# First attention: the copy of the output bank's low rows moved ahead of the negated maxima in odd steps

## The chip, the cores and the metric

The kernel is one program for one core of a Trainium2 chip. It runs a whole stack of four sublayers in a single launch. The metric is the device time in microseconds (us); lower is better. TensorE is called PE here, VectorE DVE, ScalarE ACT, GpSimd POOL, and the DMA queue that SyncE feeds SP. Of each time several executions are made and the median is given; the profile is one further execution.

## The reference

Four sublayers work on x of shape (4, 512, 512), each followed by a residual and a layer norm:

```python
x = _layernorm(x + _L0_attn_ref(x, W_qkv, W_out, s))
x = _layernorm(x + _L0_ffn_ref(x, lut, gate_idx, up_idx, down_idx))
x = _layernorm(x + _L1_attn_ref(x, W_Q, W_K, W_V, W_O))
x = _layernorm(x + _L1_ffn_ref(x, w_gate_up, w_proj))
```

The change touches only the first attention: 32 query heads in 8 groups of 4, one key and value head for each group, head size 64, rotary embedding of q and k, and a sink logit per head:

```python
attn = jnp.einsum('bqhmd,bkhd->bhmqk', q, k) * sm_scale
attn = jnp.where(mask, -jnp.inf, attn)
w = softmax(concat([attn, sink]), axis=-1)[..., :-1]
out = jnp.einsum('bhmqk,bkhd->bqhmd', w, v).reshape(B, L, NQ * HD)
return out @ W_out
```

The masked keys are those of a window of 128 positions up to the query's own.

## The kernel before

All arithmetic is single precision, made on PE from pairs: each operand is split into a high part (rounded to the format that PE multiplies) and the remainder, the low part, and the products are summed in PSUM. The split of a tile takes a cast on ACT (high) and a subtraction on DVE or POOL (low).

The first attention (trace up to about 1375 us of 2612.5) is written as 32 units, one for each group g and batch b. A unit has 4 heads and 8 steps, two for each head. The steps are numbered 0 to 7 here, by `st` in the code. In a step, each engine runs its own hand-written program; the order of the work on an engine is the order of its code, and semaphores alone tie the engines together. There are three stages of a head in flight at once:

- PE computes two score tiles into two of the four banks of S (`scores`); DVE takes the row maxima of both (`maximum`, L800, into `b_mx`).
- One step later ACT turns the maxima into the negated bias (`negated_maximum`: L660 writes `b_over`, L663 writes `b_nm`, 128x2 each) and takes two exponentials out of S (`exponentials`, L677, into `b_probs`). After every second step L682 does the sink (`b_es`).
- Three steps after the scores, PE transposes the probabilities into the two banks of T (L445), ACT casts them (L708, `b_pT_hi`), DVE subtracts (L849, `b_pT_lo`), and PE multiplies with the values into O (L462). Steps 3, 4 do head 0, steps 5, 6 head 1, steps 7, 0 head 2, steps 1, 2 head 3. So O is complete at the end of each even step.

V is stored as high and low columns side by side, 64 and 64. So O holds a head's output as two halves: rows 0 to 63 and rows 64 to 127, which must be added. In each odd step, ACT copies rows 64 to 127 out of the bank (`low_half`, L645; `low_half_first`, L649, once) into one half of `b_o32`, and DVE adds rows 0 to 63 of the bank (`add_halves`, L813). In the trace `b_o32` is printed as `b_o`. Head 0 and 2 use rows 0 to 63 of `b_o32`, heads 1 and 3 rows 64 to 127. The copy that stands in step 5 belongs to head 0, in step 7 to head 1, in step 1 to head 2 of the unit before, in step 3 to head 3 of the unit before.

The copy waits for two things: `av_done` (PE's last product into O, in the step before) and `o_lo` (POOL has read `b_o32` of the previous pair, L533). The maxima wait for `mx_done` (DVE's L800 of the step before).

Around this, a unit makes its queries and keys: PE projects into bank M (L324), ACT copies M out (L631, `rope_evacuate`), DVE shuffles (L828), POOL does the rotary arithmetic (L504, L505, L508), ACT casts (L637, `rope_split`, in steps 1, 3 and 6), POOL subtracts (L512). In bank M also go the output projection (L83 to L85), which DVE adds to x (L823, `add_output`), and the transposed reciprocals of the denominators (L337, `transpose_spread`, in steps 3 and 7). In step 7 L337 waits for the last L823 that reads M. POOL and DVE also build weights for the next sublayer (L550, L781, L795).

ACT's code for one step, before the change, is: negated maximum; in odd steps the low half; two casts of T; the copies or casts of the step; two exponentials; the cast of a rotated tile.

Of the kernel before, what the change touches and what calls it, by code (L numbers as in the profile page):

```python
# [102 lines left out]
def head_of(s, lag):  # L103

    return (s - lag) // 2


def first_attention(s, xT_hi, xT_lo):
    nc = s.nc
    with ExitStack() as ctx:  # L110
# [512 lines left out]
        def _(act):  # L623
            def rope_evacuate(r, v_read):

                act.wait_ge(rope_m, r + 1)
                if not isinstance(r, int) or r > 0:
                    act.wait_ge(rope_lo, r)
                if v_read is not None:
                    act.wait_ge(v_m, v_read)  # L630
                nc.scalar.copy(rope_x[:], s.M[:]).then_inc(rope_in, 1)  # L631

            def rope_split(r, rows):
                act.wait_ge(rope_r, r + 1)
                if not isinstance(r, int) or r > 0:
                    act.wait_ge(stacked, 64 * r)
                nc.scalar.copy(rope_h[rows, :], rope_x[rows, :]).then_inc(rope_hi, 1)  # L637

            def low_half(g, b, st):
                u = B * g + b  # L640
                head = head_of(st, 5)
                act.wait_ge(av_done, GQ * u + head + 1)
                if head != 0 or not isinstance(u, int) or u > 0:
                    act.wait_ge(o_lo, 2 * u + head // 2)
                nc.scalar.copy(o32[HD * (head % 2):HD * (head % 2 + 1), :], s.O[HD:P, :]).then_inc(o_low, 1)  # L645

            def low_half_first(g, b, st):
                act.wait_ge(av_done, head_of(st, 5) + 1)
                nc.scalar.copy(o32[HD * (head_of(st, 5) % 2):HD * (head_of(st, 5) % 2 + 1), :],  # L649
                               s.O[HD:P, :]).then_inc(o_low, 1)  # L650

            def negated_maximum(g, b, st):

                m = STEPS * (B * g + b) + st - 1
                h, c = divmod(st - 1, 2)
                two = slice(2 * c, 2 * c + 2)
                if st == 1 and b == 0:
                    act.wait_ge(sink_done, g + 1)
                act.wait_ge(mx_done, m + 1)
                nc.scalar.activation(over[:, h % 2, two], mx[:, (st - 1) % 2, :], ACT.Relu,  # L660
                                     bias=nsink_g[:, h % GQ:h % GQ + 1], scale=SCALE).then_inc(over_done, 1)
                act.wait_ge(over_done, m + 1)
                nc.scalar.activation(nm[:, h % 2, two], over[:, h % 2, two], ACT.Identity,  # L663
                                     bias=nsink_g[:, h % GQ:h % GQ + 1], scale=-1.0).then_inc(nm_ready, 1)

            def exponentials(g, b, st, before):
                u = B * g + b
                m = STEPS * u + st - 1
                h, c = divmod(st - 1, 2)
                if c == 0 and (before or h >= 2):  # L670
                    act.wait_ge(t_ready, 4 * (GQ * u + h) - 4)
                if c == 0 and h % 2 == 0 and before:
                    act.wait_ge(den_sum, 2 * u + h // 2 - 1)
                act.wait_ge(nm_ready, m + 1)
                for i in range(2):
                    t = 2 * c + i
                    last = nc.scalar.activation(probs[:, h % 2, t, :], s.S[:, 2 * ((st - 1) % 2) + i, :], ACT.Exp,  # L677
                                                bias=nm[:, h % 2, t:t + 1], scale=SCALE,
                                                accum_out=rs[:, h % GQ, t:t + 1])
                last.then_inc(s_free, 1)  # L680
                if c == 1:
                    nc.scalar.activation(es[:, h % GQ, :], over[:, h % 2, :], ACT.Exp, scale=-1.0).then_inc(es_done, 1)  # L682

            def o_split(pair, p):
                act.wait_ge(o_norm, pair + 1)
                nc.scalar.copy(o[0][:, p, :], o32[:]).then_inc(o_hi, 1)  # L686

            def weight_split(count, part, whi):
                act.wait_ge(raw_in, 16 * count)
                nc.scalar.copy(whi, part).then_inc(raw_hi, 1)  # L690

            def unit(g, b, before, this):
                u = B * g + b
                full, half = slice(0, P), slice(0, HD)
                for st in range(STEPS):
                    late = this if st >= 5 else before
                    if this if st >= 1 else before:
                        negated_maximum(g, b, st)
                    if st % 2 and late:
                        if before or st > 5:  # L700
                            low_half(g, b, st)
                        else:
                            low_half_first(g, b, st)
                    if this if st >= 3 else before:
                        j = STEPS * u + st - 3
                        for i in range(2):
                            act.wait_ge(t_ready, 2 * j + 1 + i)
                            nc.scalar.copy(pT[0][:, i, :], s.T[:, i, :]).then_inc(t_hi, 1)  # L708
                    if st == 0 and before:
                        o_split(2 * u - 2, 0)  # L710
                    if st == 2 and this:
                        rope_evacuate(NBLOCK * u + 3, None)
                    if st == 4 and before:
                        o_split(2 * u - 1, 1)
                    if st == 5 and this:
                        rope_evacuate(NBLOCK * u + 4, u + 2)
                    if this if st >= 1 else before:
                        exponentials(g, b, st, before)
                    if not this:
                        continue  # L720
                    if st == 0:
                        rope_evacuate(NBLOCK * u + 2, None)
                    if st == 1:
                        rope_split(NBLOCK * u + 2, full)
                    if st == 3:
                        rope_split(NBLOCK * u + 3, half)
                    if st == 6:
                        rope_split(NBLOCK * u + 4, full)
                    if st == 7 and b == 0:
                        if before:  # L730
                            act.wait_ge(out_m, QT * u)
                        weight_split(2 * g + 2, raw_o, wo[0][:])
                    if st == 5 and b == 2:
                        act.wait_ge(rope_m, NBLOCK * u + 5)
                        weight_split(2 * g + 3, raw_w[:, :, W_FIRST], wq[0][:, :, W_FIRST])
                    if st == 1 and b == B - 1:
                        act.wait_ge(rope_m, NBLOCK * u + 3)
                        weight_split(2 * g + 3, raw_w[:, :, W_REST], wq[0][:, :, W_REST])
# [25 lines left out]
            for b in range(B):  # L764
                unit(0, b, b > 0, True)
            for g in range(1, NKV):
                for b in range(B):
                    unit(g, b, True, True)
            unit(NKV, 0, True, False)

        @block.vector
# [1384 lines left out]
```

## Time and profile before

| | us |
|---|---|
| median of 3 runs | 2613.84 |
| lowest and highest | 2613.04, 2614.39 |
| the profiled execution: its time | 2614.35 |
| its span | 2612.5 |
| mean granted clock of PE | 0.983 |

| engine | busy us | share |
|---|---|---|
| PE | 2440.9 | 93% |
| DVE | 1967.7 | 75% |
| ACT | 1566.6 | 60% |
| POOL | 1254.2 | 48% |

The share of an engine is an average over sublayers. The first attention is over half of the span, and there PE is busier than on average. The views used below are: the page's summary, busy time in given stretches, the list of waits (which engine sat idle, before what, and whose work ended that), and the timeline of an engine, in which a row gives start, duration, engine, line, operation, tiles, and in brackets how long the engine was idle before it and what released it. Two rows may overlap by about 0.1 us, since an engine starts an instruction while the last one drains.

### The profile page before, as it was taken

What the parts mean: (1) busy time and instruction counts of PE and PEld (TensorE: products, weight loads), DVE (VectorE), ACT (ScalarE), POOL (GpSimd) and SP (SyncE); (2) the same over time, 40 slices, a digit from 0 to 9 for tenths busy, and PEclk for the clock granted to TensorE, in tenths of its full rate; (3) what the DMA queues carried; (4) which work ended last, traced back from release to release, by engine and by line L of the source; (5) the groups of instructions that cost most, each with busy time, mean ns of one, the idle gap of its engine ahead of it and who ended that gap; (6) DMA issues with size and microseconds to landing.
All of it is one profiled execution on the core that took longest, in us unless ns stands there. A gap on an engine that the chain in (4) does not pass through costs nothing. (4 is left out here: it accounts for less than half of the span.)

```text
span 2612.5 us, 37230 instructions
## 1 busy us (share of the span) xinstructions
PE 2440.9 (93%) x12364; PEld 1908.4 (73%) x12364; DVE 1967.7 (75%) x3278; ACT 1566.6 (60%) x3727; POOL 1254.2 (48%) x1088
## 2 busy tenths in 40 slices
PE   6999999999999999999987899997999997999997
PEld 5677777777777777777765677775777785788886
DVE  4888888888888888888876888885677676344544
ACT  4777777777777777777763333333776665433231
POOL 3677776777767777676752201000221111344443
PEclk9999999999999999999998999998999999999999
DMA  4222222222222222222213222212332230200000
GB/s 136 57 54 66 60 60 63 54 59 67 55 65 58 53 67 60 66 57 54 65 45 125 79 80 72 70 52 86 77 77 58 64 73 17 84 14 17 17 1 32
DMA packets 109902, 157.84 MB, mean 60 GB/s; under 512 B 15120, under 2 KB 55568, under 8 KB 109200
## 3 DMA queue, kind: packets, MB, share of 16 engines
q1 hardware_dynamic: 109712, 155.47, 22.1%
q8 instruction: 99, 1.62, 0.3%
q14 instruction: 91, 0.75, 0.1%
HBM read 59.86 MB, written 19.01 MB: 30 GB/s over the span
## 5 line engine op out<-in xcount | busy, mean ns | idle before, releaser
L849 DVE TENSOR_TENSOR b_pT_lo<-T,b_pT_hi 128x512 fp32r<-128x512 f32 x512 | 329.0, 684 | 66.6 <-ACT b_pT_hi L708 64.1
L800 DVE TENSOR_REDUCE b_mx<-S 128x2 f32<-128x1024 f32 x256 | 312.1, 1219 | 56.0 <-PE S L431 56.0
L677 ACT ACTIVATE b_probs<-S,b_nm 128x512 f32<-128x512 f32 x512 | 351.0, 699 | 0.0
L708 ACT CAST b_pT_hi<-T 128x512 fp32r<-128x512 f32 x512 | 274.2, 587 | 40.5 <-PE T L445 37.4
L445 PE MATMUL T<-ident,b_probs 128*128 128x128 f32 x2048 | 269.6, 275 | 21.8 <-ACT b_probs L677 19.1
L445 PEld LDWEIGHTS T<-ident,b_probs 128*128 128x128 f32 x2048 | 234.8, 141 | 75.1 <-ACT b_probs L677 49.2
L462 PE MATMUL O<-b_pT_hi,b_v 128*128 128x512 f32 x512 | 215.0, 420 | 16.1 <-DVE b_pT_lo L849 14.7
L504 POOL TENSOR_TENSOR b_rope_x<-b_rope_x,b_cos 128x512 f32<-128x512 f32 (+1 forms) x97 | 161.7, 1667 | 133.0 <-DVE b_rope_s L828 132.9
L462 PE MATMUL O<-b_pT_lo,b_v 128*128 128x512 f32 x512 | 201.6, 394 | 0.0
L1612 POOL TENSOR_TENSOR e_lo<-wq_sum,e_hi 128x512 fp32r<-128x512 f32 x32 | 42.9, 1339 | 314.4 <-ACT e_hi L1654 314.4
L431 PE MATMUL S<-b_kl,b_qs 128*128 128x512 f32 x512 | 182.2, 437 | 0.0
L324 PE MATMUL M<-xT_hi,b_wq_hi 128*128 128x512 f32 x388 | 161.6, 417 | 7.1 <-POOL b_wq_lo L555 3.8
L424 PE MATMUL S<-b_kh,b_qs 128*128 128x512 f32 x512 | 165.8, 405 | 0.0
L2010 DVE TENSOR_TENSOR f_h<-f_silu,O 128x512 f32<-128x512 f32 x64 | 44.0, 687 | 154.7 <-PE O L1904 125.3
L637 ACT CAST b_rope_h<-b_rope_x 128x512 fp32r<-128x512 f32 (+1 forms) x97 | 60.2, 621 | 167.1 <-POOL b_rope_x L508 167.1
L324 PE MATMUL M<-xT_hi,b_wq_lo 128*128 128x512 f32 x388 | 156.1, 402 | 0.0
L324 PE MATMUL M<-xT_lo,b_wq_hi 128*128 128x512 f32 x388 | 153.8, 396 | 0.0
L462 PEld LDWEIGHTS O<-b_pT_hi,b_v 128*128 128x128 f32 x512 | 96.3, 188 | 72.7 <-DVE b_pT_lo L849 35.2
L512 POOL TENSOR_TENSOR b_rope_l<-b_rope_x,b_rope_h 128x512 fp32r<-128x512 f32 (+1 forms) x97 | 134.8, 1390 | 24.2 <-ACT b_rope_h L637 23.4
L1956 POOL TENSOR_TENSOR f_square<-f_h 128x512 f32<-128x512 f32 x60 | 62.5, 1042 | 163.9 <-DVE f_h L2010 163.9
L533 POOL TENSOR_TENSOR b_o_lo<-b_o,b_o_hi 128x512 fp32r<-128x512 f32 x64 | 84.7, 1324 | 109.8 <-ACT b_o_hi L686 109.8
L508 POOL TENSOR_TENSOR b_rope_x<-b_rope_x,b_rope_s 128x512 f32<-128x512 f32 (+1 forms) x97 | 125.1, 1290 | 15.0 <-POOL b_rope_s L505 0.9
(252 smaller groups left out, 7138.1 us busy)
## 6 DMA issues: line engine op xcount, KB each, us to landing
b_qs<-b_rope_h SPq DMA_DIRECT2D x128, 128.0 KB, 2.3
b_qs<-b_rope_l SPq DMA_DIRECT2D x128, 128.0 KB, 2.3
d_q_raw<-in_w_ternary SPq DMA_DIRECT2D x96, 128.0 KB, 2.2
b_idx<-in_idx SPq DMA_DIRECT2D x33, 260.0 KB, 2.6
b_kh<-b_rope_h SPq DMA_DIRECT2D x66, 128.0 KB, 2.3
b_kl<-b_rope_l SPq DMA_DIRECT2D x66, 128.0 KB, 2.3
w<-b_wsel SPq DMA_DIRECT2D x32, 260.0 KB, 2.0
e_kh<-e_hi SPq DMA_DIRECT2D x64, 128.0 KB, 2.3
```

The source lines that it names most:

```text
L324: ins = nc.tensor.matmul(s.M[:], *products[i], start=i == 0, stop=i == len(products) - 1)
L424: nc.tensor.matmul(s.S[:, bank, :], qs[:, h, P * t:P * (t + 1)], kh[:, b % 2, :], start=True, stop=False)
L431: last = nc.tensor.matmul(s.S[:, bank, :], qs[:, h, P * t:P * (t + 1)], kl[:, b % 2, :], start=False, stop=True)
L445: last = nc.tensor.transpose(s.T[:, i, P * t:P * (t + 1)], probs[:, head % 2, t, P * kt:P * (kt + 1)], s.ident[:])
L462: last = nc.tensor.matmul(s.O[:], v[:, par, 2 * c + i, :], pT[part][:, i, :], start=c + i + part == 0, stop=c + i + part == 3)
L504: nc.gpsimd.tensor_tensor(rope_x[rows, :], rope_x[rows, :], cos[rows, :], ALU.mult).then_inc(rope_cos, 1)
L508: nc.gpsimd.tensor_tensor(rope_x[rows, :], rope_x[rows, :], rope_s[rows, :], ALU.add).then_inc(rope_r, 1)
L512: nc.gpsimd.tensor_tensor(rope_l[rows, :], rope_x[rows, :], rope_h[rows, :].bitcast(F32), ALU.subtract).then_inc(rope_lo, 1)
L677: last = nc.scalar.activation(probs[:, h % 2, t, :], s.S[:, 2 * ((st - 1) % 2) + i, :], ACT.Exp, bias=nm[:, h % 2, t:t + 1], scale=SCALE, ...
L708: nc.scalar.copy(pT[0][:, i, :], s.T[:, i, :]).then_inc(t_hi, 1)
L800: nc.vector.reduce_max(mx[:, st % 2, :], s.S[:, 2 * (st % 2):2 * (st % 2) + 2, :], AX.X).then_inc(mx_done, 1)
L849: nc.vector.tensor_tensor(pT[1][:, i, :], s.T[:, i, :], pT[0][:, i, :].bitcast(F32), ALU.subtract).then_inc(t_lo, 1)
```

## The change

In ACT's program of the first attention, the block that calls `low_half` (or `low_half_first`) is put ahead of the call of `negated_maximum` in the same step. It runs in odd steps. Nothing else is edited: no instruction is added or removed, and each keeps its waits.

```diff
                 for st in range(STEPS):
                     late = this if st >= 5 else before
-                    if this if st >= 1 else before:
-                        negated_maximum(g, b, st)
                     if st % 2 and late:
                         if before or st > 5:
                             low_half(g, b, st)
                         else:
                             low_half_first(g, b, st)
+                    if this if st >= 1 else before:
+                        negated_maximum(g, b, st)
                     if this if st >= 3 else before:
                         j = STEPS * u + st - 3
```

ACT, end of step 6 and step 7 of a unit, before the change. L637 is the cast that ends step 6, L708 the two casts of T in step 7, L677 the exponentials:

```order
55 L637 CAST b_rope_h<-b_rope_x 128x512 [waits b_stacked,b_rope_r]
56 L660 ACTIVATE b_over<-b_mx,b_nsink_g 128x2 [waits b_mx_done]
57 L663 ACTIVATE b_nm<-b_over,b_nsink_g 128x2 [waits b_over_done]
58 L645 COPY b_o32<-O 64x512 [waits b_o_lo,b_av_done]
59 L708 CAST b_pT_hi<-T 128x512 [waits b_t_ready] x2
60 L677 ACTIVATE b_probs,b_rs<-S,b_nm 128x512 [waits b_nm_ready,b_t_ready]
```

The same place after the change:

```order
55 L637 CAST b_rope_h<-b_rope_x 128x512 [waits b_stacked,b_rope_r]
56 L645 COPY b_o32<-O 64x512 [waits b_o_lo,b_av_done]
57 L660 ACTIVATE b_over<-b_mx,b_nsink_g 128x2 [waits b_mx_done]
58 L663 ACTIVATE b_nm<-b_over,b_nsink_g 128x2 [waits b_over_done]
59 L708 CAST b_pT_hi<-T 128x512 [waits b_t_ready] x2
60 L677 ACTIVATE b_probs,b_rs<-S,b_nm 128x512 [waits b_nm_ready,b_t_ready]
```

The copy has moved two places forward, and the two small instructions now stand between it and the casts. The order on PE, DVE, POOL and SP is the same in both kernels. On DVE, in a stretch like the one that follows, the instruction fed by the copy (L813) stands ahead of the subtractions fed by the casts (L849), and these ahead of what comes after:

```order
66 L813 TENSOR_TENSOR b_o32<-O,b_o32 64x512 [waits b_o_low]
67 L849 TENSOR_TENSOR b_pT_lo<-T,b_pT_hi 128x512 [waits b_t_hi] x2
68 L818 TENSOR_TENSOR b_o32<-b_o32,M 128x512 [waits b_o_add,b_rb_m]
69 L800 TENSOR_REDUCE b_mx<-S 128x2 [waits b_s_ready]
70 L781 TENSOR_SCALAR b_bit2<-b_idx 128x520
```

This is step 3 of a unit; here nothing has moved.

## Rows read from the trace of the kernel before

**Rows 1.** Busy time in one unit's stretch: PE, PEld, DVE, ACT, POOL; clock

```profile
693.00:733.84 40.84, 39.84 (x217) 30.66 (x216) 35.66 (x57) 30.77 (x81) 28.16 (x26) 1.00 0.26 66
```

**Rows 2.** Waits, 80 to 1320 us: who, for whom, us in total, times, longest

```profile
ACT b_rope_h L637 <- POOL b_rope_x L508: 155.3, 90, 2.3
...
PEld T L445 <- ACT b_probs L677: 42.9, 60, 1.0
...
DVE b_o L813 <- ACT b_o L645: 27.6, 60, 0.9
...
PE M L337 <- DVE x L823: 9.9, 30, 0.6
```

**Rows 3.** Timeline of ACT, step 7 of one unit

```profile
729.88 0.62 ACT L637 CAST b_rope_h<-b_rope_x 128x512 fp32r<-128x512 f32 x1 [1.94 <-POOL b_rope_x L508]
730.40 0.29 ACT L660 ACTIVATE b_over<-b_mx,b_nsink_g 128x2 f32<-128x2 f32 x1
730.73 0.30 ACT L663 ACTIVATE b_nm<-b_over,b_nsink_g 128x2 f32<-128x2 f32 x1
731.05 0.58 ACT L645 COPY b_o<-O 64x512 f32<-64x512 f32 x1
731.66 1.08 ACT L708 CAST b_pT_hi<-T 128x512 fp32r<-128x512 f32 x2
```

**Rows 4.** Timeline of DVE, the same step

```profile
730.29 0.75 DVE L795 COPY_PREDICATED b_wsel<-b_bit,b_odd 128x520 f32<-128x520 uint16 x1
731.66 0.68 DVE L813 TENSOR_TENSOR b_o<-O,b_o 64x512 f32<-64x512 f32 x1 [0.62 <-ACT b_o L645]
732.38 1.29 DVE L849 TENSOR_TENSOR b_pT_lo<-T,b_pT_hi 128x512 fp32r<-128x512 f32 x2
733.59 0.68 DVE L823 TENSOR_TENSOR x<-x,M 128x512 f32<-128x512 f32 x1
```

**Rows 5.** Timeline of PE, the same step: last product into O, and L337

```profile
730.17 0.39 PE L462 MATMUL O<-b_pT_lo,b_v 128*128 128x512 f32 x1
...
734.32 0.66 PE L337 MATMUL M<-ident,b_spread 128*128 128x128 f32 x4 [0.35 <-DVE x L823]
```

**Rows 6.** Timeline, step 2 and step 5 of the same unit, ACT, DVE and PE

```profile
706.66 0.30 ACT L663 ACTIVATE b_nm<-b_over,b_nsink_g 128x2 f32<-128x2 f32 x1
...
706.87 1.05 ACT L708 CAST b_pT_hi<-T 128x512 fp32r<-128x512 f32 x2
...
707.47 1.29 DVE L849 TENSOR_TENSOR b_pT_lo<-T,b_pT_hi 128x512 fp32r<-128x512 f32 x2 [1.40 <-ACT b_pT_hi L708]
...
721.92 0.70 PE L431 MATMUL S<-b_kl,b_qs 128*128 128x512 f32 x2
...
722.66 1.23 DVE L800 TENSOR_REDUCE b_mx<-S 128x2 f32<-128x1024 f32 x1 [0.43 <-PE S L431]
```

**Rows 7.** Timeline, step 1 of the same unit, ACT and PE

```profile
699.85 0.59 ACT L631 COPY b_rope_x<-M 128x512 f32<-128x512 f32 x1 [1.26 <-PE M L324]
700.33 0.30 ACT L660 ACTIVATE b_over<-b_mx,b_nsink_g 128x2 f32<-128x2 f32 x1
700.34 0.40 PE L462 MATMUL O<-b_pT_lo,b_v 128*128 128x512 f32 x1
...
701.59 1.08 ACT L708 CAST b_pT_hi<-T 128x512 fp32r<-128x512 f32 x2
...
705.82 0.62 ACT L637 CAST b_rope_h<-b_rope_x 128x512 fp32r<-128x512 f32 x1 [1.81 <-POOL b_rope_x L508]
```

**Rows 8.** Timeline, end of step 4 and step 5, POOL, ACT and DVE

```profile
717.66 1.29 POOL L533 TENSOR_TENSOR b_o_lo<-b_o,b_o_hi 128x512 fp32r<-128x512 f32 x1 [0.44 <-ACT b_o_hi L686]
...
718.81 0.21 ACT L682 ACTIVATE b_es<-b_over 128x4 f32<-128x4 f32 x1
...
720.33 0.68 DVE L813 TENSOR_TENSOR b_o<-O,b_o 64x512 f32<-64x512 f32 x1 [0.31 <-ACT b_o L645]
...
720.94 1.29 DVE L849 TENSOR_TENSOR b_pT_lo<-T,b_pT_hi 128x512 fp32r<-128x512 f32 x2
```

## The prediction

> **What bounds the kernel now.** I read the busy time first. In a stretch of exactly one unit PE is busy 39.84 of 40.84 us at a clock of 1.00 [rows 1]. So a unit is PE's own work plus about 1 us of gaps, and only what widens or closes one of those gaps can move the time. There are 32 units, so 0.1 us per unit is about 3 us, and 0.2% of the time (5.2 us, about what a measurement of this kernel can tell from no change) needs 0.17 us per unit.
>
> Next I read the list of waits for PE's gaps [rows 2]. Two matter. PE's loads for the transposes wait for exponentials (60 times, at steps 3 and 5 of each unit). L337 waits for DVE's L823, 30 times, 9.9 us in total, about 0.33 us each: that is the gap in step 7. The largest wait in the list is not PE's at all: ACT's L637 waits for POOL, 155.3 us in 90 times. It is important for another reason. ACT takes its work in order, so a delay ahead of L637 is used up in that wait as long as it is smaller.
>
> **Which gap can the change reach?** The copy stands in steps 1, 3, 5 and 7. The exponentials for which PE waits in steps 3 and 5 are those of steps 2 and 4. Both come on ACT behind an L637 that waits for POOL: 1.81 us in step 1 [rows 7], and 1.7 us in the mean of all 90 such waits (155.3 / 90, [rows 2]). POOL's rotation in its turn hangs on PE's projection through L631 and DVE's shuffle, not on the copy. So the shifts of steps 1 and 3 end in those waits. Step 7 is different: there DVE's order is L813 (fed by the copy), two L849 (fed by the casts), L823, and L823 releases PE [rows 4, 5]. Nothing between absorbs a shift. So the sum is made in step 7.
>
> **Step 7, as it is.** ACT: L660 at 730.40, L663 at 730.73, copy at 731.05, first cast at 731.66 [rows 3]. DVE: idle from 731.04 to 731.66 for the copy, then L813, first L849 at 732.38, L823 at 733.59, ending 734.27; PE's L337 starts at 734.32 [rows 4, 5]. The first L849 stands 0.72 after L813. It could have begun 0.60 after the first cast, that is at 732.26: the 0.60 is the distance in step 2, where L849 waits for the cast and nothing else [rows 6]. So L813 is what sets it now, by 0.12 us.
>
> **Step 7, changed.** The copy may start once O is complete. PE's last product starts at 730.17 and takes 0.39 [rows 5], which makes 730.56. A consumer starts 0.04 behind a modelled end of PE: 721.92 + 0.70 = 722.62 against 722.66 [rows 6]. So the copy starts at 730.60; ACT itself is free at 730.50 [rows 3]. The copy waits 0.1 us for PE that it did not wait before, and L660, L663 and the casts are queued behind it. Then:
> - L813 can start when the copy ends, 730.60 + 0.58 + 0.03 = 731.21, 0.45 earlier than now. By that path the first L849 would start at 731.93.
> - L660 follows 0.61 after the copy starts (the distance copy to cast, 731.05 to 731.66), at 731.21. L663 follows 0.33 later, at 731.54.
> - The cast. Here is the unknown. In a step without the copy, the cast follows L663 by 0.21 [rows 6], overlapping its end. But the copy, which reads O from row 64, follows L663 by 0.32, 0.02 after its end, and the cast behind it also starts only 0.03 after the copy's end [rows 3]; other casts overlap their forerunner by 0.1. So ACT gives up the overlap when the starting row of what it reads changes. In the new order two small instructions that don't read PSUM lie between copy and cast. If the change of row is noticed only between neighbours, the distance is 0.21; if it is noticed by the next reader of PSUM, 0.32. In the old order the copy itself was held after two such small instructions, behind an earlier PSUM reader that started at row 0, so I take 0.32.
> - Cast at 731.54 + 0.32 = 731.86, against 731.66 now: 0.20 later. First L849 at 731.86 + 0.60 = 732.46, against 732.38: **0.08 us later**. The gain of 0.45 us for L813 is real but it stops at the cast, which has become what L849 waits for.
>
> The other ends of that unknown: with 0.21 for the cast, L849 starts at 732.35, 0.03 earlier. If ACT also overlaps L660 with the copy (0.48 instead of 0.61, the distance L631 to L660 in step 1 [rows 7]), it is 732.22, 0.16 earlier. Upwards the rows offer nothing more than 0.08 here.
>
> DVE shows the same kind of loss, and there it goes by rows of the tile: L849 stands 0.72 behind L813 in step 7, where L813 writes rows 64 to 127, but 0.61 behind it in step 5, where it writes rows 0 to 63 [rows 4, 8].
>
> The Trainium skill, page "VectorE: DVE Perf Modes", section "Two Vector instructions with no wait between them", says that an instruction is held until all earlier ones have finished if its input starts in another quadrant of 32 partitions than the input that was last read from the same memory. It is stated of VectorE alone; the 0.61 and 0.72 agree with it. Carried over to ScalarE it holds the cast even behind the two small instructions; the sum would be the 0.08 above. Were ScalarE to compare neighbours only, it would be 0.03 the other way.
>
> **Step 1.** The copy waits for PE: 700.34 + 0.40 + 0.04 = 700.78, where L660 stood at 700.33 [rows 7]. The casts come at 700.78 + (0.48 to 0.61) + 0.33 + (0.21 to 0.32), 701.80 to 702.04, which is 0.21 to 0.45 later than 701.59. The delayed casts, L849 and exponentials are covered by ACT's 1.81 us of waiting before L637 [rows 7] and by DVE's 1.40 us before the next L849 [rows 6]. Cost on the path: 0.
>
> **Steps 3 and 5.** In step 3 O is long complete and ACT moves at most 0.14 us; covered by the next wait for POOL. In step 5 the copy's other wait comes close: POOL's L533 ends at 718.95 and ACT is free at 719.02 [rows 8], so it costs nothing by 0.04 to 0.07 us; if POOL were later by 0.5 us, the casts would shift by as much, and PE's products of step 5, which stand behind an output projection, would still not wait. Value 0 for both, in either direction.
>
> **The sum.** 30 units, counted by the 30 waits of L337, times 0.08 us is 2.4 us. Against the profiled execution, 2614.35 + 2.4 = 2616.8; its own time lies 0.5 us over the median of the runs, so the median should be 2613.84 + 2.4 = 2616.2. That is +0.09%, no difference that can be told.
>
> **Rivals.**
> - *Neighbours only.* Cast 0.21 behind L663: 30 x -0.03 = -0.9, 2612.9. For it: the row where L708 follows L663. Against: it needs ACT to forget the copy's row over two instructions. With the full overlap, 30 x -0.16 = -4.8, 2609.0.
> - *The copy was the bottleneck.* DVE waits 27.6 us for it in 60 times [rows 2], and PE's gap behind L823 closes if L813 runs 0.45 us earlier: up to 9.9 us, 2603.9. Against: it needs the casts not to be later, and they are queued behind the copy's wait for PE, L660 and L663.
> - *Slower, in step 1.* The copy's wait for av_done holds L660, the casts and the exponentials by 0.21 to 0.45 us, and this passes on to PE in steps 2 and 3. It decides only from the point where ACT's wait before L637 is smaller than the delay. At the mean of 0.33 us in 30 units that is +9.9, 2623.7. Against: 1.81 us of cover.
> - *The change does nothing on ACT* because both waits are always met: excluded in steps 1 and 7, where av_done comes 0.1 us or more after ACT is free; in steps 3 and 5 it is so, and costs nothing.
>
> **Chances.** The forecast (cast held, +2.4) 0.55; neighbours only (-0.9) 0.24, full overlap (-4.8) 0.07; the copy as the bottleneck 0.04; step 1 passing on 0.10. The range 2611.5 to 2620 takes in the first two, with the spread of the runs (1.35 us) at either end and a further 2 us above for waits that I have put at zero. Slower by over 0.2% (above 2619.1) is the last rival and a tail of the forecast: 0.12. Faster by over 0.2% (below 2608.6): the bottleneck rival and part of the full overlap: 0.06. The rest, 0.82, lies within 0.2%.
>
> **What the profile of the changed kernel would show.** Right: ACT's L645 in step 7 starts about 0.10 after L637 ends, with a short wait for PE's O; L813 0.45 earlier, with DVE's idle time now in front of L849 and put down to the cast; the cast 0.32 behind L663; PE's wait at L337 up from 0.33 to about 0.41 each; in step 1 the copy 0.45 after where L660 stood, and L637's wait shorter by 0.2 to 0.45. The casts 0.21 behind L663 would show the first rival. A wait at L337 that is gone, or waits of PE for exponentials in steps 3 and 5 that have grown, would show that my choice of step 7 as the only place was wrong.

## The result, and the profile after

| | before | changed |
|---|---|---|
| median of 10 runs, us | 2613.35 | 2621.73 |
| lowest and highest, us | 2609.42, 2617.16 | 2616.67, 2627.66 |
| the profiled execution: time and span, us | 2614.35, 2612.5 | 2619.24, 2617.4 |

The ratio is 1.0035, with a 95% interval of 1.0027 to 1.0044. The changed kernel is slower, by some 9 us or 0.35%, where I had said 2.4 us and a range up to 2620.

The list of waits of the changed kernel, 80 to 1320 us, is to be held against [rows 2]. Columns: who waited, before what, released by whom, us in total, times, longest.

```profile
ACT b_rope_h L637 <- POOL b_rope_x L508: 151.5, 90, 2.6
...
DVE b_pT_lo L849 <- ACT b_pT_hi L708: 81.0, 120, 1.9
...
PE M L337 <- DVE x L823: 13.6, 30, 0.7
PE O L462 <- DVE b_pT_lo L849: 12.9, 23, 0.9
...
ACT b_o L645 <- PE O L462: 11.4, 30, 1.4
...
DVE b_o L813 <- ACT b_o L645: 5.4, 30, 0.4
```

Two of these lines, as they read in the kernel before:

```profile
DVE b_pT_lo L849 <- ACT b_pT_hi L708: 58.1, 60, 1.9
...
PE O L462 <- DVE b_pT_lo L849: 6.9, 16, 0.9
```

Three things are to be seen. DVE's wait for the copy fell from 27.6 to 5.4 us, and its wait for the casts rose from 58.1 us in 60 places to 81.0 in 120. L337's wait rose from 9.9 to 13.6 us, 0.12 us each. And PE's L462 waits 12.9 us for L849 in 23 places, where it waited 6.9 us in 16. The prediction did not look at this line. Seven new waits, some 0.85 us each, stand in it.

Step 7 of the unit that answers to [rows 3 to 5], timeline of ACT, DVE and PE:

```profile
733.66 0.62 ACT L637 CAST b_rope_h<-b_rope_x 128x512 fp32r<-128x512 f32 x1 [1.95 <-POOL b_rope_x L508]
734.37 0.58 ACT L645 COPY b_o<-O 64x512 f32<-64x512 f32 x1
734.98 0.30 ACT L660 ACTIVATE b_over<-b_mx,b_nsink_g 128x2 f32<-128x2 f32 x1
735.31 0.30 ACT L663 ACTIVATE b_nm<-b_over,b_nsink_g 128x2 f32<-128x2 f32 x1
735.63 1.08 ACT L708 CAST b_pT_hi<-T 128x512 fp32r<-128x512 f32 x2
```

```profile
734.99 0.68 DVE L813 TENSOR_TENSOR b_o<-O,b_o 64x512 f32<-64x512 f32 x1 [0.16 <-ACT b_o L645]
736.25 1.29 DVE L849 TENSOR_TENSOR b_pT_lo<-T,b_pT_hi 128x512 fp32r<-128x512 f32 x2 [0.58 <-ACT b_pT_hi L708]
737.46 0.68 DVE L823 TENSOR_TENSOR x<-x,M 128x512 f32<-128x512 f32 x1
```

```profile
733.94 0.39 PE L462 MATMUL O<-b_pT_lo,b_v 128*128 128x512 f32 x1
...
738.19 0.66 PE L337 MATMUL M<-ident,b_spread 128*128 128x128 f32 x4 [0.45 <-DVE x L823]
```

The step came out as the prediction worked it out. The copy starts 0.04 behind PE's end (733.94 + 0.39 = 734.33), L660 stands 0.61 behind it, L663 0.33, the cast 0.32. L849 waits 0.58 us for the cast. From PE's last product into O to L337 it is now 738.19 - 733.94 = 4.25 us, against 734.32 - 730.17 = 4.15.

What the prediction did not have is at the end of the same step, in units with b = 0 (one unit in four). There POOL also splits the output weights (L555), behind ACT's cast L690, and then does L533 of the next unit's step 0. DVE does a select (L795) and L778, the first bit of the next indices. Before, POOL and DVE:

```profile
735.10 2.38 POOL L555 TENSOR_TENSOR b_wo_lo<-b_raw,b_wo_hi 128x1024 fp32r<-128x1024 f32 x1 [1.42 <-ACT b_wo_hi L690]
738.05 1.52 POOL L533 TENSOR_TENSOR b_o_lo<-b_o,b_o_hi 128x512 fp32r<-128x512 f32 x1 [0.57 <-ACT b_o_hi L686]
```

```profile
735.91 2.20 DVE L795 COPY_PREDICATED b_two<-b_bit,b_odd 128x520 f32<-128x520 uint16 x1
738.01 0.40 DVE L778 TENSOR_SCALAR b_bit<-b_idx 128x520 uint16<-128x520 uint16 x1
```

Changed:

```profile
739.08 2.40 POOL L555 TENSOR_TENSOR b_wo_lo<-b_raw,b_wo_hi 128x1024 fp32r<-128x1024 f32 x1 [1.61 <-ACT b_wo_hi L690]
741.92 1.29 POOL L533 TENSOR_TENSOR b_o_lo<-b_o,b_o_hi 128x512 fp32r<-128x512 f32 x1 [0.44 <-ACT b_o_hi L686]
```

```profile
739.78 2.31 DVE L795 COPY_PREDICATED b_two<-b_bit,b_odd 128x520 f32<-128x520 uint16 x1
741.98 1.51 DVE L778 TENSOR_SCALAR b_bit<-b_idx 128x520 uint16<-128x520 uint16 x1
```

Before, L778 starts 0.04 us ahead of L533 and takes 0.40; L533 takes 1.52. Changed, L533 starts 0.06 ahead and takes its 1.29, and L778 takes 1.51: it ends 0.28 behind the end of L533. Each time, the one that starts second takes longer: L533 by 0.23 us, L778 by 1.11. L795 shows the same against L555: 2.20 us, where another L795 takes 0.75 [rows 4]. In the other three units of four L533 starts over 1.1 us behind L778, and L778 takes 0.41 to 0.43 us in both kernels. The Trainium skill, page "SBUF — State Buffer", section "SBUF: two separate sides", says that VectorE and GpSimd share one pair of ports under an exclusive lock, which a VectorE instruction needs if it runs in a mode that uses two ports or has two inputs in SBUF: the one that starts first holds the pair for the whole instruction and the other is blocked. The trace agrees, with 0.40 and 1.51 us for the same instruction.

L778 is ahead of the next step's L849, the maximum and the shuffle L828 on DVE, and that shuffle starts the rotation on POOL. The delay comes out at PE in step 2, in the waits of ACT's L637 and then PE's L462:

```profile
751.67 0.63 ACT L637 CAST b_rope_h<-b_rope_x 128x512 fp32r<-128x512 f32 x1 [2.59 <-POOL b_rope_x L508]
...
754.07 0.50 PE L462 MATMUL O<-b_pT_hi,b_v 128*128 128x512 f32 x1 [0.85 <-DVE b_pT_lo L849]
```

In the kernel before, that L462 has no wait, and the same L637 waited 1.81 us:

```profile
746.66 0.62 ACT L637 CAST b_rope_h<-b_rope_x 128x512 fp32r<-128x512 f32 x1 [1.81 <-POOL b_rope_x L508]
```

Over the whole first attention, I took the start of L337 in step 7 in each of the 32 units; there are 31 distances between them, called periods below. In the 7 that run from a b = 0 unit to the next one the mean grew by 1.27 us (40.84 to 42.11); in 23 others by 0.14 us (41.13 to 41.27); the remaining one is the first, which belongs to a b = 0 unit too and had the long L778 already. All 31 sum to 1278.57 us before and 1290.83 changed: +12.3 us, of which 7 x (1.27 - 0.14) = 7.9 is put down to L778; the experiments below test this.

### The profile page after: what moved, and what is told of

It reads as the page before. It is cut to its first block and busy times, and to the rows that moved or that the text cites. A ratio compares the mean times of both kernels' runs of the same rounds, so it can differ in the third digit from the quotient of the medians.

```text
span 2617.4 us, 37230 instructions
## 1 busy us (share of the span) xinstructions
PE 2435.8 (93%) x12364; PEld 1902.4 (73%) x12364; DVE 1975.0 (75%) x3278; ACT 1570.0 (60%) x3727; POOL 1253.3 (48%) x1088
## 5 line engine op out<-in xcount | busy, mean ns | idle before, releaser
L849 DVE TENSOR_TENSOR b_pT_lo<-T,b_pT_hi 128x512 fp32r<-128x512 f32 x512 | 329.6, 685 | 92.6 <-ACT b_pT_hi L708 89.2
L800 DVE TENSOR_REDUCE b_mx<-S 128x2 f32<-128x1024 f32 x256 | 312.1, 1219 | 59.8 <-PE S L431 59.8
L677 ACT ACTIVATE b_probs<-S,b_nm 128x512 f32<-128x512 f32 x512 | 351.1, 700 | 0.0
L708 ACT CAST b_pT_hi<-T 128x512 fp32r<-128x512 f32 x512 | 274.3, 587 | 40.7 <-PE T L445 37.4
L462 PE MATMUL O<-b_pT_hi,b_v 128*128 128x512 f32 x512 | 216.2, 422 | 22.7 <-DVE b_pT_lo L849 20.3
L462 PE MATMUL O<-b_pT_lo,b_v 128*128 128x512 f32 x512 | 202.1, 395 | 0.0
L637 ACT CAST b_rope_h<-b_rope_x 128x512 fp32r<-128x512 f32 (+1 forms) x97 | 60.4, 622 | 163.8 <-POOL b_rope_x L508 163.8
L462 PEld LDWEIGHTS O<-b_pT_hi,b_v 128*128 128x128 f32 x512 | 96.3, 188 | 84.1 <-DVE b_pT_lo L849 45.8
L533 POOL TENSOR_TENSOR b_o_lo<-b_o,b_o_hi 128x512 fp32r<-128x512 f32 x64 | 83.2, 1300 | 113.0 <-ACT b_o_hi L686 113.0
```

The source lines that it names most:

```text
L462: last = nc.tensor.matmul(s.O[:], v[:, par, 2 * c + i, :], pT[part][:, i, :], start=c + i + part == 0, stop=c + i + part == 3)
L800: nc.vector.reduce_max(mx[:, st % 2, :], s.S[:, 2 * (st % 2):2 * (st % 2) + 2, :], AX.X).then_inc(mx_done, 1)
L849: nc.vector.tensor_tensor(pT[1][:, i, :], s.T[:, i, :], pT[0][:, i, :].bitcast(F32), ALU.subtract).then_inc(t_lo, 1)
```

## The experiments

The figure used beside the medians is the length of the first attention in the profile, from the first to the last start of `add_halves` (128 instructions). The whole says less: what follows the last of these starts took 1241.3 to 1252.7 us in the 14 profiles, with no edit beyond the first attention. A small part of the length is clock: in the last 12 us the mean granted clock of PE was 1.00 in twelve of the profiles, but 0.87 in that of the full change and in that of "casts first, step 7". The stretch between the last two groups of L337 took 13.2 and 13.4 us there in place of 12.1, so 1.1 and 1.4 us of their lengths are clock. The 31 periods end before it.

| kernel | first attention, us | longest L778, us | median, us | ratio to before, 95% |
|---|---|---|---|---|
| before | 1300.5 | 1.51 (once) | 2613.35 | |
| full change | 1314.2 | 1.52 | 2621.73 | 1.0027 to 1.0044 |
| step 7 only | 1312.1 | 1.53 | 2627.21 | 1.0036 to 1.0060 |
| steps 1, 3, 5 only | 1300.5 | 1.52 (once) | 2611.22 | 0.9988 to 1.0006 |
| full, L533 late | 1303.3 | 0.43 | 2617.76 | 1.0004 to 1.0021 |
| before, L778 late | 1309.0 | 1.51 | 2622.41 | 1.0020 to 1.0041 |
| full, L778 ahead of select | 1305.0 | 2.58 | 2614.77 | 1.0005 to 1.0022 |
| before, L778 ahead of select | 1301.9 | 2.48 | 2611.46 | 0.9994 to 1.0012 |
| casts first, step 7 | 1300.5 | 2.63 | 2613.35 | 0.9999 to 1.0016 |
| casts first, odd steps | 1298.5 | 2.63 | 2610.07 | 0.9985 to 1.0003 |
| casts first, step 7, L778 ahead | 1298.6 | 2.52 | 2610.46 | 0.9983 to 1.0000 |
| casts first, odd steps, L778 ahead | 1297.3 | 2.47 | 2609.96 | 0.9979 to 0.9998 |
| casts first, step 7, POOL waits | 1291.2 | 2.61 (once) | 2600.11 | 0.9944 to 0.9971 |
| casts first, odd steps, POOL waits | 1290.8 | 2.63 (once) | 2602.09 | 0.9949 to 0.9974 |

The ratio of each is against the runs of the kernel before that were made with it. Each L778 of 2.4 us and more stands in one unit alone. The source lines of these kernels are shifted by a few. In the rows of the experiments L784, L781, L779 and L783 are the L778 of the text, L798 and L800 its L795, L818 its L813, L850, L852 and L854 its L849, L463 its L462; on ACT L647, L692 and L711 are its L645, L690 and L708.

**Which step.** The new order in step 7 alone, and in the other three alone:

```diff
+                    first = st == 7
+                    if st % 2 and late and first:
+                        ...
                     if this if st >= 1 else before:
                         negated_maximum(g, b, st)
-                    if st % 2 and late:
+                    if st % 2 and late and not first:
                         ...
```

The cuts (...) stand for the calls of `low_half` and `low_half_first`. In the second kernel the first line is `first = st != 7`.

> The changed order (copy of O ahead of L660 and L663) in step 7 alone; steps 1, 3 and 5 as before. Theory: all of the loss enters in step 7. L849 there starts some 0.1 us later, so PE's L337 waits 0.1 us more in each of 30 units (about +4 us), and by the same 0.1 us DVE's L778 at the end of the step comes to start behind POOL's L533 in the units with b = 0, where it then takes 1.5 us in place of 0.4 (7 units, about +8 us). Expected: first attention 11 to 12 us longer than before, time 2621 to 2625 us, as the full change. Rival, step 1: the copy's wait for PE is what is paid; then this kernel is at the time of before, 2613 us.

> The changed order in steps 1, 3 and 5; step 7 as before. Theory: nothing, 2613 us within 2 us, L337's wait as before (about 9.9 us), L778 0.4 us in every unit but the first. The copy in step 1 waits about 0.35 us for PE and this is used up in ACT's wait before L637. Rival, step 1: 2618 us or more, with PE's waits for L849 or for exponentials grown.

The instruction L778 (here L784), in the first and in the second kernel, with shortest, median and longest duration in ns, and first and last start:

```profile
L784 DVE TENSOR_SCALAR b_bit<-b_idx x33: 411/420/1531, 36.8 to 1365.5; 128x520 uint16<-128x520 uint16 x33
```

```profile
L784 DVE TENSOR_SCALAR b_bit<-b_idx x33: 403/415/1518, 35.6 to 1352.3; 128x520 uint16<-128x520 uint16 x33
```

The longest is 1.5 us in both, since the first unit has one even before the change; in the 7 later b = 0 units it is 1.51 to 1.53 us with step 7 alone, and 0.40 to 0.41 without it. L337's wait is 13.0 us with step 7 alone (29 times), 10.1 us without it. The 31 periods grew by 11.6 us in sum in the first, and shrank by 0.3 in the second. So the loss enters in step 7 alone, and steps 1, 3 and 5 cost nothing. The median of the first kernel, 2627.21, is 2 us above the 2621 to 2625 expected, though its first attention is 11.6 us longer, as expected; the rest of the program is where it differs, and why stays open. In step 1 the copy did wait for PE, 11.4 us in 31 places in the second kernel too, without any effect on the time: the rival of the prediction that ended on the slower side had the right sign and the wrong place.

**Who starts first.** If the meeting of L778 and L533 is the cause, the loss must go when L533 alone is put a little later in the changed kernel, and must appear when L778 alone is put a little later in the kernel before. `small` is true in units with b = 1:

```diff
-            def o_rest(pair, p):
+            def o_rest(pair, p, small=False):
                 pool.wait_ge(o_hi, pair + 1)
+                if small:
+                    nc.gpsimd.tensor_copy(late_p[:, 0:1], lut[:, 0:1])
```

```diff
                         select(u, 5)
+                        if b == 0:
+                            for i in range(2):
+                                nc.vector.tensor_copy(late_v[:, i:i + 1], lut[:, i:i + 1])
                         take_bit0(u + 1, b + 1)
```

> The full change, and in the units with b = 1 a tiny POOL copy (128x1) between the wait for ACT's L686 and L533, so that L533 starts 0.1 to 0.2 us later. Theory: L778 of DVE now starts first again and takes 0.4 us; 7 units give back 1.1 us each, about 8 us: 2613.5 to 2616 us, 3 to 4 us above before (the wait of L337 stays up). Rival: the 1.5 us of L778 come from elsewhere (the position of its reads, the select ahead of it); then L778 stays at 1.5 us and the time at 2621 us or a little more.

> The kernel before, with two tiny DVE copies (128x1) ahead of L778 in step 7 of the units with b = 0, so that L778 starts 0.1 to 0.2 us later and nothing else is changed. Theory: L533 of POOL starts first in 7 units, L778 takes 1.5 us, the first attention is about 8 us longer, 2621 us. Rival (L778's start against L533's does not matter): at most 0.2 us in each of 8 units, 2613 to 2615 us.

L778 in the one and in the other:

```profile
L781 DVE TENSOR_SCALAR b_bit<-b_idx x33: 407/416/429, 37.1 to 1356.7; 128x520 uint16<-128x520 uint16 x33
```

```profile
L779 DVE TENSOR_SCALAR b_bit<-b_idx x33: 412/419/1506, 34.9 to 1359.5; 128x520 uint16<-128x520 uint16 x33
```

In the first, L533 starts 0.07 us behind L778 in all eight b = 0 units, L778 takes 0.43 us at most, and the first attention is 10.9 us shorter than with the full change: 1.1 of it is the clock, 8.0 the 7 units, 0.95 the first unit, which lost its long L778 too. The periods are 0.09 to 0.18 us above before nearly everywhere: that is what is left, the wait at L337. In the second, L533 starts 0.07 to 0.09 us ahead in the 7 units, each of these takes 1.18 to 1.23 us more, and the others, which don't get the two copies, do not change in the mean. The first unit gets the copies and had the long L778 already; its period is the same within 0.02 us. PE's wait at L462 goes with it, in the first kernel and in the second:

```profile
PE O L463 <- DVE b_pT_lo L852: 5.5, 14, 0.5
```

```profile
PE O L463 <- DVE b_pT_lo L850: 13.1, 23, 0.9
```

A shift of some 0.1 us makes or removes 8 us in these 7 units. Both came out as the theory said; the median of the first is 2 us above what was expected.

**The select in L778's place.** Both kernels with the two DVE instructions of step 7 exchanged:

```diff
-                        select(u, 5)
                         take_bit0(u + 1, b + 1)
+                        select(u, 5)
```

> The full change, and on DVE in step 7 L778 placed ahead of the select (L795) instead of behind it. Theory: in the units with b = 0 both now start well ahead of POOL's L533, so none of them is caught behind it; 8 us back against the full change, 2613.5 to 2616 us. Rival: the select now is the one that starts behind L533 and takes 1 us more; then 2621 us as with the full change.

> The kernel before, with L778 ahead of the select in step 7. Theory: the order of the two costs nothing by itself and the meeting with L533 was won already in 7 of 8 units: 2611 to 2613 us, no difference. Rival: L778, put where POOL's L550 or L555 works, takes longer in all units; then 2614 us or more.

As expected. L778 is now the one that stands behind L555 and takes 1.86 to 1.98 us in the 7 later b = 0 units, but both have started before L533 does. Of the full change only the 0.13 us per unit remain (1305.0 against 1300.5), and on the kernel before the exchange does nothing that can be measured.

**The gain that was there.** In the full change the casts are queued behind the copy's wait for PE and behind L660 and L663. If instead the casts come directly behind the copy, L849 is bound by L813 again. The first kernel does so in step 7, the second in all odd steps (`st % 2 == 1` in the first line):

```diff
+                    cast_first = st == 7
-                    if this if st >= 1 else before:
+                    if not cast_first and (this if st >= 1 else before):
                         negated_maximum(g, b, st)
                     if st % 2 and late:
                         ...
                         for i in range(2):
                             act.wait_ge(t_ready, 2 * j + 1 + i)
                             nc.scalar.copy(pT[0][:, i, :], s.T[:, i, :]).then_inc(t_hi, 1)
+                    if cast_first and (this if st >= 1 else before):
+                        negated_maximum(g, b, st)
```

> In step 7 of each unit ACT's order is: copy of O, the two casts of T (L708), and only then L660 and L663; the other steps are as before the change. Theory: in the full change the gain of the copy was lost because the casts were queued behind L660 and L663 and the copy's wait for PE. Now the first cast stands 0.61 behind the copy, about 731.21 on the clock of the unit shown, and L849 is bound by L813 again, 0.45 us earlier than before the change. L337's wait (9.9 us in 30 units) closes: 8 to 10 us, 2603 to 2605 us, with L778 at 0.4 us. The exponentials of step 7 start some 0.2 us later, with cover. Rival: the later exponentials or a next wait at L337 (its bank, the scores ahead of it) takes it back; then 2611 to 2614 us.

> The same order (copy, casts, L660, L663, exponentials) in all odd steps. Theory: steps 1, 3 and 5 are off the path, so the same time as with step 7 alone, 2603 to 2605 us. Rival: in steps 1, 3 and 5 the exponentials come later by up to 0.6 us (step 1, which also waits for PE) and something shows it; then 1 to 5 us more than with step 7 alone.

The theory was half right. In the first kernel the period falls by 0.39 us in the mean outside b = 0, and L337's wait, 0.33 us each before, is gone from PE's list. In the 7 others it rises by 1.37 us. Where PE's list had L337, between these two lines, it has nothing:

```profile
PE T L445 <- ACT b_probs L677: 14.2, 33, 0.5
PE O L462 <- DVE b_pT_lo L852: 13.7, 27, 0.9
```

L778 starts 0.55 us behind L533 here: PE is earlier, so ACT's L686 and with it L533 are, while DVE's L795 still stands behind L555. I had expected L778 at 0.4 us and 2603 to 2605 us. The two effects cancel, and the time is that of before, inside the 2611 to 2614 of the rival, but not by the rival's cause. With the order in all odd steps it is the same (2610.07 us, periods 1276.3 against 1277.3 in sum). Expecting the earlier exchange to help, I ran it on these two:

> Step 7 with the order copy, casts, L660, L663 on ACT, and L778 ahead of the select on DVE. Theory: the 0.42 us that the ACT order gave in the units with b other than 0 now comes in all of them, since L778 no longer starts behind L533: 31 periods from step 7 to step 7 sum to about 1278.6 - 31 x 0.42 = 1265.5 us, and the time is about 13 us under before, 2597 to 2600 us. Rival: with PE earlier in step 7 the select is now the one that meets L533, and the 7 units lose their 1.3 us still; then 2607 to 2609 us.

> The same with copy, casts, L660, L663 in all odd steps. Theory: steps 1, 3 and 5 are off the path, the same time as with step 7 alone within 2 us, 2597 to 2600 us. Rival: 3 us or more apart from it, either way.

The rival was right: the select is now caught, the 7 periods still lose some 1.4 us each, and the times are 2 us under those of before (2612.46 in the same runs) in place of 13. The end of step 7 in a b = 0 unit of the first kernel, DVE, then POOL:

```profile
733.90 2.30 DVE L781 TENSOR_SCALAR b_bit<-b_idx 128x520 uint16<-128x520 uint16 x1
736.13 1.83 DVE L798 COPY_PREDICATED b_two<-b_bit,b_odd 128x520 f32<-128x520 uint16 x1
```

```profile
733.52 2.40 POOL L555 TENSOR_TENSOR b_wo_lo<-b_raw,b_wo_hi 128x1024 fp32r<-128x1024 f32 x1 [1.67 <-ACT b_wo_hi L690]
735.88 1.48 POOL L533 TENSOR_TENSOR b_o_lo<-b_o,b_o_hi 128x512 fp32r<-128x512 f32 x1
```

L533 follows L555 without a gap, so whatever DVE has there waits twice. That leaves POOL's side to fix the order. There L533 has time: behind it POOL is idle for some 2.4 us. The two kernels with the casts first, L778 back in its old place, get a wait in POOL's step 0:

```diff
                     if st == 0 and before:
+                        if this:
+                            pool.wait_ge(bit0_done, u + 1)
                         o_rest(2 * u - 2, 0)
```

> Step 7 with the order copy, casts, L660, L663 on ACT (L778 in its old place), and POOL's L533 of step 0 waits for DVE's L778 (a wait on bit0_done), so that L533 can't be ahead of it. Theory: L778 takes 0.4 us in all units, L533 starts 0.5 to 1.1 us later in the units with b = 1, where POOL has idle time behind it; the gain of 0.42 us then comes in all units: 31 periods of 1265 to 1267 us, 2597 to 2601 us. Rival: it was not the meeting of the two that cost 1.3 us per b = 0 unit in this order but what is ahead of it (the select behind L555); then 1276 to 1278 us and 2608 to 2611 us.

> The same wait with copy, casts, L660, L663 in all odd steps. Theory: as with step 7 alone, 1264 to 1267 us for the 31 periods, 2597 to 2601 us. Rival: L533, later by up to 1.1 us, now holds the copy of step 1 or 5, since the copy waits for it and stands first; then 3 us or more above the kernel with step 7 alone.

POOL in the same place of the first of these, then the copy and the casts on ACT and what follows on DVE:

```profile
729.91 2.39 POOL L555 TENSOR_TENSOR b_wo_lo<-b_raw,b_wo_hi 128x1024 fp32r<-128x1024 f32 x1 [1.69 <-ACT b_wo_hi L692]
733.29 1.29 POOL L533 TENSOR_TENSOR b_o_lo<-b_o,b_o_hi 128x512 fp32r<-128x512 f32 x1 [1.00 <-DVE b_bit L783]
```

```profile
725.15 0.58 ACT L647 COPY b_o<-O 64x512 f32<-64x512 f32 x1
725.75 1.07 ACT L711 CAST b_pT_hi<-T 128x512 fp32r<-128x512 f32 x2
```

```profile
725.76 0.68 DVE L818 TENSOR_TENSOR b_o<-O,b_o 64x512 f32<-64x512 f32 x1 [0.18 <-ACT b_o L647]
726.47 1.29 DVE L854 TENSOR_TENSOR b_pT_lo<-T,b_pT_hi 128x512 fp32r<-128x512 f32 x2
...
730.30 2.61 DVE L800 COPY_PREDICATED b_two<-b_bit,b_odd 128x520 f32<-128x520 uint16 x1
732.81 0.41 DVE L783 TENSOR_SCALAR b_bit<-b_idx 128x520 uint16<-128x520 uint16 x1
```

L778 is back at 0.41 us, L337's wait is gone, and the kernel is faster than before and than the full change: 2600.11 us against 2611.52 us of the kernel before in the same runs, ratio 0.9958 (0.9944 to 0.9971). Its first attention is 9.3 us shorter than before. The 31 periods sum to 1269.3 us and not to the 1265 to 1267 expected: in b = 0 units the period is still 0.3 us above before, with L795 at 2.61 us behind L555, which starts later since ACT's L690 stands behind later exponentials. I read this from the rows; no edit tested it. With the order in all odd steps the time is the same (2602.09 us, intervals overlap), 1 us above the range expected. The wait alone, on the kernel before, was not run, so the gain is shown for the wait and the new order together.

## Why the prediction was wrong, point by point

- *What bounds the kernel, and which gap the change can reach.* PE with 1 us of gaps per unit, and step 7 as the only place: right. The new order in step 7 alone gives the whole loss, in the other three steps nothing.
- *Step 7, the copy, L813, L660, L663, the cast.* Right. The cast was held, 0.32 behind L663. The step was mis-sized only slightly: 0.08 us predicted, L337's wait rose by 0.12 (3.7 us in 30 units), the period by 0.14. The 0.45 us for L813 came too: it starts 1.05 us behind PE's last product into O in place of 1.49.
- *Steps 1, 3, 5: zero.* Right.
- *The sum.* Wrong. It ended at L337 and was multiplied by 30 equal units. The step that failed is "nothing between absorbs a shift. So the sum is made in step 7": I followed PE's path to L337, and not what else of ACT's queue moved. The casts moved by 0.20 us, the chain to L337 by 0.10. The exponentials and ACT's L690 behind the casts, POOL's L555 behind that and DVE's L795 and L778 behind L555 moved with the casts. L533 hangs on PE and moved with L337. Counted from PE's last product into O, L555 stands at 5.14 us and no longer at 4.93, L778 at 8.04 and no longer at 7.84, but L533 at 7.98 after 7.88. So L778 moved by 0.1 us against L533, and the two stood 0.04 us apart. That is 7 x 1.13 = 7.9 us, three times the whole sum, for a term that was put at nothing. The prediction also said that POOL's rotation hangs on PE's projection and DVE's shuffle, not on the copy; it left out that the shuffle stands behind L778 in DVE's queue. The rows were within reach: L778 at 0.40 to 0.42 us in all but one place and at 1.51 there, and an L795 of 2.20 us beside ones of 0.75.
- *The rivals.* None named this. The one on the slower side gave 2623.7 us, not far from the measured time, by a mechanism that the kernel with steps 1, 3 and 5 excludes. The right number would have been luck. "The copy was the bottleneck" had a true core: L337's wait does close once the casts are not behind the two small instructions.
- *What stays open.* The first attention in the profile is 13.7 us longer, 12.6 without the clock at its end; the median of the whole is 8.4 us longer, the interval 7.1 to 11.5. With step 7 alone it is the other way: 11.6 and 14.4 us. What follows the first attention differs by up to 11 us among the profiles, and I have not settled whether differences of some 4 us are more than that.

## What to carry to other kernels

Before an instruction is moved on one engine, follow everything behind it in that engine's queue to the other engines, not only the path that sets the end: two chains that move by different amounts can change who comes first where two engines meet. Look for one instruction with two durations in the trace, here 0.40 and 1.51 us: each place where it stands close to the switch is a cliff that a shift of 0.1 us can cross. Here an explicit wait on the side that has slack fixed the order, and only then did the small gain of a better order show.

## What the runs showed of the hardware that I had not expected

- DVE and POOL keep each other out, on an instruction that only masks 16-bit integers in SBUF: L778 takes 0.40 us or 1.51 us depending on a lead of 0.03 to 0.09 us. When it is second, it ends 0.28 to 0.29 us behind the end of L533, whether L533 was 0.06 us ahead (full change) or 0.55 (casts first, step 7): the hold lasts to the end of the first instruction. L533 is held the other way, 1.52 in place of 1.29 us.
- ScalarE gives up the overlap with its forerunner as if it compared starting rows, for each memory by itself. This is read from rows; no edit tested it. Behind the copy that wrote rows 64 to 127 of `b_o32` L660 stands at 0.61 us (734.37 to 734.98); behind one that wrote rows 0 to 63 at 0.49. In both cases the copy reads O from row 64 and the cast T from row 0, and the cast is held behind L663, at 0.32 us and not the 0.21 of [rows 6], though two instructions that don't read PSUM lie between. The rows of step 1, where the copy writes rows 0 to 63:

```profile
704.54 0.58 ACT L645 COPY b_o<-O 64x512 f32<-64x512 f32 x1 [0.33 <-PE O L462]
705.03 0.29 ACT L660 ACTIVATE b_over<-b_mx,b_nsink_g 128x2 f32<-128x2 f32 x1
705.36 0.30 ACT L663 ACTIVATE b_nm<-b_over,b_nsink_g 128x2 f32<-128x2 f32 x1
705.68 1.08 ACT L708 CAST b_pT_hi<-T 128x512 fp32r<-128x512 f32 x2
```

The Trainium skill, page "VectorE: DVE Perf Modes", section "Two Vector instructions with no wait between them", states for VectorE that an instruction is held if an input or its output starts in another quadrant than the last one in the same memory. These rows fit that on ScalarE, at 0.1 us for each held instruction.
